# Ternary stage: the three-tap convolution computed by matmuls with tap-scaled weights

### What is the reference?

```python
def act_quant(x):
    scale = 127.0 / jnp.clip(jnp.max(jnp.abs(x), axis=-1, keepdims=True), 1e-05)
    return jnp.clip(jnp.round(x * scale), -128, 127) / scale

def weight_quant(w):
    scale = 1.0 / jnp.clip(jnp.mean(jnp.abs(w)), 1e-05)
    return jnp.clip(jnp.round(w * scale), -1, 1) / scale

def bit_linear(x, w):
    xq = x + jax.lax.stop_gradient(act_quant(x) - x)
    wq = w + jax.lax.stop_gradient(weight_quant(w) - w)
    return jnp.einsum('bsd,hd->bsh', xq, wq)

def depthwise_conv1d(x_bcl, w, b):
    y = jax.lax.conv_general_dilated(x_bcl, w, window_strides=(1,), padding=[(1, 1)],
        dimension_numbers=('NCH', 'OIH', 'NCH'), feature_group_count=x_bcl.shape[1])
    return y + b[None, :, None]

h = bit_linear(x, w1)                                   # 128 -> 512
h = depthwise_conv1d(h.transpose(0, 2, 1), conv_w, conv_b)
h = jax.nn.silu(h.transpose(0, 2, 1))
return bit_linear(h, w2)                                # 512 -> 128
```

### What was edited?

The dequantising factor is multiplied into the tokens before they are transposed, so that the tokens are float32 and no longer whole numbers. Three float32 copies of the first weights are prepared once, each multiplied by one tap (the taps are loaded as rows repeated on all partitions, 256 KB each, into buffers that the layer before has left). For each block three matmuls add into one PSUM bank: the middle tap, and the outer two over tokens shifted by one. ScalarE applies silu with the bias straight from the bank. The operations of VectorE on a block, the middle-tap operation of ScalarE, and the diagonal matrices and matmuls that spread the factor over the partitions are gone. The places of the step list stay as they were.

```diff
-            win = loaded("bit", 2)
+            win, taps_in = loaded("bit", 2), loaded("l2f_taps", 3)
             slab["C"].at = slab["D"].at = 0
             cut, cutd = slab["C"].cut, slab["D"].cut
-            wq = cut([P, 2, F], BF16)
+            wq = cut([P, F], BF16)
+            tap1 = cut([P, F])
+            taps = (wf[:, 0, :], tap1, wf[:, 1, :])
             asum, wmean, wsc = cut([P, 2]), cut([P, 2]), cut([P, 2])
             amax, qs, deq = cut([P, UT]), cut([P, UT]), cut([P, UT])
-            sets = [dict(rnd=c([P, UT, D]), xiT=c([P, UN], BF16), dq=c([P, UN]), hT=c([P, UN]), sT=c([P, FB, UN]))
+            sets = [dict(rnd=c([P, UT, D]), xiT=c([P, UN]), sT=c([P, FB, UN]))
                     for c in (cut, cutd)]
-            diag = cut([P, UT, P])
             amax2, qs2, deq2 = cut([P, 2]), cut([P, 2]), cut([P, 2])
             hr = cut([P, F])
             his = [cutd([P, F], BF16) for _ in range(2)]
+            tap0_row = slab["D"].slab[:, slab["D"].at:slab["D"].at + F]
             hiTs = [cutd([P, F], BF16) for _ in range(2)]
+            slab["C"].at = max(slab["C"].at, 3072)
             for k in "CD":
                 after_l2f[k] = slab[k].at
 
             def in_sync():
                 load("bit", wf, ins["b_w"])
                 load("bit", cv, ins["b_conv"])
+
+            def on_sync(u):
+
+                if u == 0:
+                    sync.wait_ge(*done("L1f", 1))
+                    load("l2f_taps", tap1, ins["b_taps"][:, 1, :])
+                    load("l2f_taps", tap0_row, ins["b_taps"][:, 0, :])
+                    load("l2f_taps", hr, ins["b_taps"][:, 2, :])
+                yield from nothing(u, 17)
 
             def set_free(lane, u):
...
                     m = T.transpose(b.ap[:, tile_cols(t)], z["rnd"][:, t, :], ident)
                 m.then_inc(b.full[0])
-                b = banks.take(N, u, "dq")
-                pe.wait_ge(*b.clear)
-                for t in range(UT):
-                    m = T.matmul(b.ap[:, tile_cols(t)], ones, diag[:, t, :],
-                                 start=True, stop=True, skip_group_check=True)
-                m.then_inc(b.full[0])
                 yield
                 for k in range(FB):
                     b = banks.take(N, u, "h", k)
                     pe.wait_ge(*b.clear)
                     pe.wait_ge(*banks(N, u, "xiT").read)
                     pe.wait_ge(sem("l2f_weights"), 1)
-                    T.matmul(b.ap[:, 0:UN], wq[:, 0, tile_cols(k)], z["xiT"],
-                             start=True, stop=True, skip_group_check=True).then_inc(b.full[0])
+                    T.matmul(b.ap[:, 0:UN], taps[1][:, tile_cols(k)], z["xiT"],
+                             start=True, stop=False, skip_group_check=True)
+                    T.matmul(b.ap[:, 1:UN], taps[0][:, tile_cols(k)], z["xiT"][:, 0:UN - 1],
+                             start=False, stop=False, skip_group_check=True)
+                    T.matmul(b.ap[:, 0:UN - 1], taps[2][:, tile_cols(k)], z["xiT"][:, 1:UN],
+                             start=False, stop=True, skip_group_check=True).then_inc(b.full[0])
                     yield
                 yield "next"
                 yb = banks.take(N, u, "last", hold=True)
@@ -1944,7 +1956,7 @@
                 for t in range(UT):
                     b = banks.take(N, u, "sT", t)
                     pe.wait_ge(*b.clear)
-                    pe.wait_ge(sem("l2f_silu"), FB * (u + 1))
+                    pe.wait_ge(*banks(N, u, "h", FB - 1).read)
...
-                V.tensor_scalar(wq, wf, -1.0, None, ALU.max).then_inc(*dve.tell(sem("l2f_weights"), 1))
+                V.tensor_scalar(wq, wf[:, 1, :], -1.0, None, ALU.max).then_inc(*dve.step())
+                V.tensor_scalar(wf[:, 0, :], wf[:, 0, :], -1.0, None, ALU.max).then_inc(*dve.step())
+                dve.settle()
+                dve.wait_ge(*taps_in)
+                V.tensor_tensor(tap1, tap1, wf[:, 0, :], ALU.mult).then_inc(*dve.step())
+                V.tensor_tensor(wf[:, 1, :], hr, wf[:, 0, :], ALU.mult).then_inc(*dve.step())
+                dve.settle()
+                V.tensor_tensor(wf[:, 0, :], tap0_row, wf[:, 0, :], ALU.mult).then_inc(
+                    *dve.tell(sem("l2f_weights"), 1))
...
-                if u:
-                    dve.wait_ge(*banks(N, u - 1, "dq").full)
                 for t in range(UT):
                     V.tensor_scalar(z["rnd"][:, t, :], xg[:, t, :], qs[:, t:t + 1], ROUND, ALU.mult,
                                     ALU.add).then_inc(*dve.step())
-                    V.tensor_scalar(diag[:, t, :], ident, deq[:, t:t + 1], None, ALU.mult).then_inc(*dve.step())
-                dve.settle()
-                V.tensor_scalar(z["rnd"], z["rnd"], ROUND, None, ALU.subtract).then_inc(
-                    *dve.tell(sem("l2f_rounded"), u + 1))
-                yield
-                yield
-                yield
-                for k in range(FB):
-                    b = banks(N, u, "h", k)
-                    dve.wait_ge(*b.full)
-                    dve.wait_ge(*banks(N, u, "dq").read)
-                    dve.settle()
-                    V.tensor_tensor(hT, b.ap[:, 0:UN], dq, ALU.mult).then_inc(*dve.tell(*b.read))
-                    dve.wait_ge(sem("l2f_middle"), FB * u + k + 1)
-                    V.scalar_tensor_tensor(sT[:, k, 1:S], hT[:, 0:S - 1], cv[:, k, 0:1], sT[:, k, 1:S], ALU.mult,
-                                           ALU.add).then_inc(*dve.step())
-                    dve.settle()
-                    V.scalar_tensor_tensor(sT[:, k, 0:S - 1], hT[:, 1:S], cv[:, k, 2:3], sT[:, k, 0:S - 1], ALU.mult,
-                                           ALU.add).then_inc(*dve.tell(sem("l2f_conv"), FB * u + k + 1))
-                    yield
+                dve.settle()
+                for t in range(UT):
+                    V.tensor_scalar(z["rnd"][:, t, :], z["rnd"][:, t, :], ROUND, deq[:, t:t + 1], ALU.subtract,
+                                    ALU.mult).then_inc(
+                        *(dve.tell(sem("l2f_rounded"), u + 1) if t == UT - 1 else dve.step()))
+                yield
+                yield
+                yield
+                yield from nothing(u, FB)
...
                 A.activation(z["xiT"], b.ap[:, 0:UN], ACT.Copy).then_inc(*act.tell(*b.read))
-                b = banks(N, u, "dq")
-                act.wait_ge(*b.full)
-                A.activation(z["dq"], b.ap[:, 0:UN], ACT.Copy).then_inc(*act.tell(*b.read))
                 yield
                 for k in range(FB):
-                    act.wait_ge(*banks(N, u, "h", k).read)
+                    b = banks(N, u, "h", k)
+                    act.wait_ge(*b.full)
                     act.wait_ge(*win)
-                    A.activation(sT[:, k, :], hT, ACT.Identity, scale=cv[:, k, 1:2], bias=cv[:, k, 3:4]).then_inc(
-                        *act.tell(sem("l2f_middle"), FB * u + k + 1))
-                    act.wait_ge(sem("l2f_conv"), FB * u + k + 1)
-                    A.activation(sT[:, k, :], sT[:, k, :], ACT.Silu).then_inc(
-                        *act.tell(sem("l2f_silu"), FB * u + k + 1))
+                    A.activation(sT[:, k, :], b.ap[:, 0:UN], ACT.Silu, bias=cv[:, k, 3:4]).then_inc(*act.tell(*b.read))
...
+    f["b_taps"] = np.broadcast_to(n["L2_ffn_conv_w"].reshape(512, 3).T[None], (P, 3, 512))
```

More of the change, by code:

```diff
@@ L1962, in on_pe @@
                     for k in range(FB):
-                        m = T.matmul(yb.ap[:, tile_cols(t)], hiTs[t][:, tile_cols(k)], wq[:, 1, tile_cols(k)], start=k == 0,
+                        m = T.matmul(yb.ap[:, tile_cols(t)], hiTs[t][:, tile_cols(k)], wq[:, tile_cols(k)], start=k == 0,
                                stop=k == FB - 1, skip_group_check=True)
@@ L1986, in set_up @@
                 dve.settle()
-                V.tensor_scalar(wq, wf, -1.0, None, ALU.max).then_inc(*dve.tell(sem("l2f_weights"), 1))
+                V.tensor_scalar(wq, wf[:, 1, :], -1.0, None, ALU.max).then_inc(*dve.step())
[7 more added lines that the diff above has]
+                    *dve.tell(sem("l2f_weights"), 1))
             def on_dve(u):
                 z = sets[u % 2]
-                hT, sT, dq = z["hT"], z["sT"], z["dq"]
                 if u == 0:
@@ L2059, in on_act @@
                 z = sets[u % 2]
-                hT, sT = z["hT"], z["sT"]
+                sT = z["sT"]
                 yield from nothing(u, 4)
@@ L2098, in on_pool @@
                 yield from nothing(u, 16)
-            return in_sync, on_pe, on_dve, on_act, on_pool
+            return in_sync, on_pe, on_dve, on_act, on_pool, on_sync
         def attention8():
```

### What did one profiled run look like?

The page is one execution under the profiler, slowest core; times in us unless marked ns, Lnnn a source line. Parts: engine busy times, 40 slices in busy tenths (PEclk is TensorE's granted clock), DMA queues, the critical chain, the costliest instruction groups (busy, mean ns, idle before and its releaser), DMA issues. The chain is left out here.

```text
span 1639.4 us, 28062 instructions
## 1 busy us (share of the span) xinstructions
PE 1211.2 (74%) x10716; PEld 919.5 (56%) x10716; DVE 845.2 (52%) x2319; ACT 699.8 (43%) x1405; POOL 472.2 (29%) x888
## 2 busy tenths in 40 slices
PE   5786956956958998457678658598968896889254
PEld 3554856846946776234345426366746674568243
DVE  4676205345555445676574573746275626552712
ACT  1212635722625554235427426245824482447021
POOL 3213330055033112233402311253134423421323
PEclk9887988987988999678769859789988898889677
DMA  8004873543603151000002600012410341135164
GB/s 246 1 1 141 251 235 101 154 136 115 189 19 113 42 168 51 1 1 1 1 0 102 209 1 1 4 61 76 136 40 23 114 137 40 39 98 143 39 194 136
DMA packets 140713, 145.84 MB, mean 89 GB/s; under 512 B 13346, under 2 KB 124962, under 8 KB 139938
## 3 DMA queue, kind: packets, MB, share of 16 engines
q1 hardware_dynamic: 133410, 129.35, 25.8%
q0 software_dynamic: 7168, 14.69, 2.9%
HBM read 106.90 MB, written 37.09 MB: 88 GB/s over the span
## 5 line engine op out<-in xcount | busy, mean ns | idle before, releaser
L310 POOL TENSOR_SCALAR rsq_v<-moment 128x2 f32<-128x2 f32 (+1 forms) x28 | 6.4, 228 | 419.3 <-DVE moment L301 392.4
L2841 DVE TENSOR_TENSOR slabG<-bank,slabG 128x256 f32<-128x256 f32 x48 | 20.3, 422 | 130.6 <-ACT slabG L2904 130.6
L2921 POOL DMA_INDIRECT L3f_rows<-xn,slabG x64 | 63.7, 995 | 75.8 <-DVE slabG L2803 57.5
L1765 DVE TENSOR_REDUCE slabA<-bank 128x2 f32<-128x512 f32 x128 | 78.5, 681 | 2.6 <-PE bank L1639 2.6
L2345 DVE TENSOR_REDUCE slabW<-slabC 128x8 f32<-128x512 f32 x48 | 32.9, 685 | 90.5 <-ACT slabC L2426 90.5
L2362 DVE TENSOR_REDUCE slabB<-bank 128x1 f32<-128x512 f32 x128 | 78.1, 679 | 0.4
L2244 PE MATMUL bank<-slabB,slabW 128*128 128x128 f32 x512 | 72.9, 287 | 2.9 <-ACT slabW L2467 2.9
L2244 PEld LDWEIGHTS bank<-slabB,slabW 128*128 128x128 f32 x512 | 65.3, 199 | 12.7 <-issue 8.6
L1832 ACT ACTIVATE slabE<-bank 128x512 f32<-128x512 f32 x112 | 57.9, 619 | 31.9 <-PE bank L1678 31.6
L1046 POOL DMA_INDIRECT slabA<-L0f_made,slabA x32 | 30.3, 948 | 127.8 <-DMA L0f_made<-slabA 118.6
L875 ACT ACTIVATE slabA<-bank,slabA 128x128 f32<-128x128 f32 x184 | 52.6, 373 | 27.7 <-PE bank L771 27.6
(11 more groups left out here) (470 smaller groups left out, 3490.1 us busy)
## 6 DMA issues: line engine op xcount, KB each, us to landing
slabA<-e_w_dram SPq DMA_DIRECT2D x46, 578.0 KB, 4.4
slabB<-e_w_dram SPq DMA_DIRECT2D x28, 768.0 KB, 4.5
slabE<-L3f_rows SPq DMA_DIRECT2D x48, 256.0 KB, 3.5
L3f_made<-slabC SPq DMA_DIRECT2D x48, 256.0 KB, 2.5
slabD<-e_w_dram SPq DMA_DIRECT2D x64, 128.0 KB
ctxT<-e_w_dram SPq DMA_DIRECT2D x64, 128.0 KB
L3f_rows<-slabG SPq DMA_DIRECT2D x4, 1536.0 KB, 17.9
L0f_rows<-slabG SPq DMA_DIRECT2D x2, 1472.0 KB, 9.3
```

The source lines that it names most:

```text
L1765: V.tensor_reduce(nmx[:, :, c, 32 * j + HD:32 * j + HD + 1], b.ap.rearrange("p (i s) -> p i s", i=2), AX.X, ALU.max, negate=True).then_inc ...
L2921: G.indirect_dma_start(sent[u % 2][r], bass.IndirectOffsetOnAxis(ap=to[u % 2][:, k, 2 * t + r:2 * t + r + 1].bitcast(U32), axis=0), xn[:, ...
```

### How fast was the old version?

| what | value |
| --- | --- |
| time, median of 3 runs | 1634.35 us (1629.46 to 1635.01) |
| profiled execution | 1640.66 us, its span 1639.4 us |
| TensorE matmuls busy (whole span) | 1211.2 us, 74% |
| VectorE busy | 845.2 us, 52% |
| ScalarE busy | 699.8 us, 43% |
| GpSimd busy | 472.2 us, 29% |
| mean granted TensorE clock | 0.84 of full |

### What did the forecast say?

The prediction took latency in the interleaved order of TensorE and VectorE, neither full, to set the pace as much as either's load. 38 us gained, less 14 and 3, gave 21 us gained: 1613 us, 8 chances in 10 for 1588 to 1642.

### Did it help?

New time over old: 0.9814, so faster.

The changed kernel takes 1605.4 us (median of 10 executions, 1593.9 to 1608.6); the kernel before, in executions taken with it, 1634.7 us (1626.6 to 1645.8). The ratio is 0.9814, with a 95% interval of 0.9781 to 0.9847, so the gain is 1.9%, 30 us of 1634.7.

A forecast was written before the change was run, and what follows sets the result against it.

The forecast's parts named there:

- VectorE's term: From 650 to 1000 us: three VectorE operations per block and waits for ScalarE go, 76 us in-order time, 38 us counted gained.
- half: Because limits alternate between VectorE and TensorE, half of each engine's change counts: 38 us gained, 14 us lost.
- TensorE's term: In the 32 blocks: three float32 matmuls replace one bf16, factor-spreading matmuls go; net about 29 us more, 14 us counted lost.
- The price of a matmul: In each block: a float32 matmul of 256 columns costs about 444 ns, three 1.33 us, against about 280 ns for bf16.
- The preparation: Once, for three weight copies: some five half-microsecond operations, about 3 us lost.
- The way to the other side: TensorE's program bounds the stretch, VectorE's relief is only idle time: 1656 us; chance of slower by over 0.5%: 0.15.

### Why was the prediction right?

**The main cause.** The change freed VectorE, whose in-order program held up the other engines in the stage. Its busy time between the first and the last matmul of the ternary stage's first layer fell from 215.0 to 170.7 us, and that stretch from 342.3 to 300.5 us. With three VectorE operations of the old sizes put back on a spare buffer, and nothing else undone, the kernel took 1625.7 us (ratio to before 0.9954) against 1605.4 (0.9814): about 23 us (some 8 either way) of the 30 gained were lost again. With ScalarE's middle-tap operation, and VectorE's wait for it, taken out of the old kernel, the time fell by 10 us (0.9939). The two add up to 33 us, beside the 30 measured; the intervals, some 8 and 5 us, are wide enough for that. The idle time that the profile puts down to a releaser would have misled here: TensorE's idle time behind ScalarE fell from 40 to 7 us and that behind VectorE only from 66 to 48, but with VectorE's load put back the first stayed at 7, the second rose to 59, and most of the gain was gone.

**The direction and the time.** Forecast were 21 us gained and 1613 us (1588 to 1642); measured were 30 us and 1605.4. The mechanism held, VectorE's in-order time relieved against added work on TensorE; the sizes of the terms came out less well than their sum.

**VectorE's term.** The prediction counted 76 us of VectorE's in-order time, 50 of work and 26 of waiting, and took half, 38 us. The work that went was 45 us over the whole program (845.2 to 800.2), 44 of them in the stage, somewhat less than 50: the tokens now need sixteen operations of about 0.29 us where eight stood, and the preparation three of about 0.69 us. With the two outer matmuls left out of the changed kernel it took 1580.3 us, ratio 0.9693, about 50 us faster than before (some 11 either way): the relief, ScalarE's included, with little of the price. Measured the other way, with the outer matmuls in place, VectorE's load and its wait came to 23 and 10 us. The 38 counted lies between these 33 and 50, so the runs neither confirm half as a measure nor give another.

**TensorE's term.** The forecast was 29 us more work, half of it, 14 us, on the path. In the stage the first layer's matmuls and those that spread the factor held TensorE for 13.7 us before and 50.2 after, 36 more. The price of the two outer matmuls is the difference between that same run and the changed kernel, about 20 us (some 13 either way), so the 14 is neither confirmed nor refuted. If the middle values of these runs, 50 and 20, are taken, both halves were too small and their errors cancel in part. That 50 less 20 gives the 30 measured proves nothing, since the 20 was itself got by subtraction.

**What "half" hid.** The terms are not independent. The three extra matmuls put into the old kernel cost nothing that could be measured (1633.1 us, ratio 1.0004); in the new kernel two of them cost 20 us. In the old one they went into TensorE's idle time, 108 us of the stage's 342. Once VectorE was relieved only 59 us of 300 were idle, and TensorE's own program came onto the path. A fixed half for either engine can't express that: the price of work on one engine depends on whether the other was relieved.

**The price of a matmul.** The prediction priced a block's three matmuls at 1.33 us, from 444 ns that it read as the time of one float32 matmul of 256 columns in the attention before. The row belongs to the attention after, and 444 ns is the mean of one record, while the profile has two overlapping records for each such matmul. From start to start, three matmuls take 1.30 us (675.07 to 676.37 us in the trace, at full granted clock), so 433 ns each. The 1.33 us a block stood, by luck and not by reading.

**The preparation.** Forecast: 3 us on the path. The chain of preparation did grow: VectorE waits 2.3 us for the taps to arrive and then multiplies three times at about 0.69 us. In the profile of the changed kernel the stage begins 2.9 us later, but with one tap in place of three, and with the load put back on VectorE, which both have the same preparation, it begins at 669.9 us, ahead of the 671.5 of before. So no cost of it on the path is shown.

**The way to the other side.** The 1656 us rested on TensorE bounding the stretch from the start, with VectorE's relief only idle time. The old kernel with three float32 matmuls added to each block refutes it: it took 1633.1 us, ratio 1.0004, so TensorE was not what bounded it.

**The clock, which the prediction left open.** The granted clock of the stage is 0.76 before and 0.89 after, and TensorE's other work there, all but the first layer's matmuls and those that spread the dequantising factor, takes 30 us less busy time (227 to 196), as much as the gain. It looks like the cause, but the runs show that it follows what VectorE does. The added matmuls alone raised it to 0.82 and gained nothing; with the outer taps left out it was 0.84 and the kernel the fastest; with the load put back on VectorE it fell from 0.89 to 0.84 although TensorE's instructions were the same. In that last run TensorE was busy 14 us longer with these same instructions. So VectorE's relief is the origin, and a part of its worth may reach the kernel by way of the clock: how much of the 30 us does was not separated.

### What carries over to other kernels?

Where engines run in order and wait for each other in turn, count an engine's operations together with the waits inside its program, and ask which other engine stands behind them: here a hop from VectorE to ScalarE and back for each block held up matmuls of a different layer. Moving such work to TensorE can pay even at three float32 matmuls for one in bf16, but here its price was too small to measure only as long as the old wait was there to hide it. A granted clock that rises after a change may be the sign of waits that went, not the origin of the gain; test it by adding the work without the relief, and the load without the work.

### What did the hardware show that was not expected?

- A float32 matmul appears as two weight loads and two matmul records, each about 378 ns long at full clock, which overlap; from start to start one matmul of 256 columns takes 433 ns (three in 1.30 us). Whoever multiplies records by their mean gets 0.76 us a matmul. At 2.4 GHz 433 ns are 1040 cycles for 256 columns. The Trainium skill, in "FP8 and Floating Point Precision", section "TensorE Precision Notes", says that true FP32 takes four passes through the array; the trace agrees, with 1040 cycles beside four times 256.
- 96 such matmuls, put into the kernel in which VectorE's chain stood, left its time at a ratio of 1.0004, with an interval of 0.3% either way.
- Silu on 128x256 elements took 473 ns from a bank and with a bias, and 416 ns from a buffer and without one; which of the two differences makes the 57 ns was not separated. They are small beside the four operations, 425 to 600 ns each, that no longer stand ahead of it.
